# One-product causal mask for the maxima's scores, and idle TensorE products in three places of a one-core transformer kernel

## The chip, the core and the metric

The kernel runs on one core of one Trainium2 chip. The metric is device time in microseconds (us): the median of the runs of one compiled program, lower is better. Every time below comes from these runs or from one profiled execution.

## What is computed

The input is `x` of 4 batches, 64 channels, 128 time steps and 64 variables. Three layers follow one another, with a layer norm over channels ahead of the second and third.

```python
h = tok_ref(x, tok_W)                       # patches of 16, real FFT, product with W: 4 x 1024 tokens x 64
h = h + attn_ref(layernorm(h), ...)         # linear layer, conv over 4 taps, scan over 1024 tokens, batch norm
h = h + ffn_ref(layernorm(h), ...)          # attention, then 8 experts
# in ffn_ref
scores = einsum('bhtd,bhsd->bhts', q, k) / sqrt(16)     # 4 heads, 1024 x 1024 per head and batch
scores = where(causal, scores, -1e30)
att = softmax(scores, axis=-1)
x = x + (att @ v) @ wo.T
out = sum over the top 2 of 8 experts of weight * ((silu(flat @ w1.T) * (flat @ w3.T)) @ w2.T)
```

Layer 2 (`attn_ref`) normalises its result over all 4 x 1024 tokens (a batch norm), so nothing of layer 3 can begin before layer 2 is done for every token.

## The kernel before, in words

All five engines run programs of their own, in the order in which the code is written, and wait for one another at semaphores. Activations lie as channels (two batches of 64, so 128 partitions) by 1024 tokens; `p` is one of 2 pairs of batches and `c` one of 2 halves of 512 tokens.

**Layer 2** is a chain of `mixer_*` steps that passes between TensorE, VectorE and ScalarE. For the last piece (p = 1, c = 1): VectorE scans (L949, L953), makes states (L962, L964); TensorE runs `mixer_y` (a product over 32 rows, L1299 through the helper at L1270); VectorE gates (`mixer_gate`, L970); TensorE runs `mixer_out`; VectorE adds and sums (`mixer_sum`, L975); ScalarE squares (L718); VectorE reduces (L1013, L1015); TensorE averages over partitions (L1367) for the batch norm, and all later work hangs on that. `plain_part` (L1339) starts the next layer's centring early. `idle_products(count, bank)` (L1231) are products of a zero tile with itself, 128x128, whose results nobody reads; `HOLD_FOR` has their counts at six places, all on TensorE's queue. A product in plain f32 is two records in the profile.

**Layer 3, scores.** The softmax needs each row's maximum first. The 160 **units** (40 per batch, `max_units`) each compute the scores of one block of 128 queries with up to 512 keys, for one head or two; VectorE takes each unit's maximum (`find_max`, L1092). Q and K have their heads on two groups of 64 partitions, so a unit's products use 64 of the 128 rows of TensorE (`rows_of`), and the group changes from head to head. Units and some other pieces are **slots** that rotate through PSUM banks 0 to 2, so TensorE can be three slots ahead of VectorE (`free_slot`). 96 of the units contain a diagonal block, which gets a causal mask by a product (identity times a mask of 0 and -1e30, in bf16) ahead of the scores that accumulate on it. Because the scores use 64 rows, the mask is two products of 64 rows each: the first writes all 128 keys, the second the last 64 (L1473 to L1478). `turn` slots (L1456) transpose the finished maxima. `hold_clock(bank, count)` (L1392) are idle products of the identity with itself; 28 (`HOLD_SCORES`) stand ahead of the first unit (L1420), behind the last rotation products (L1399 to L1416) and ahead of the waits for the queries and keys.

**Layer 3, probabilities.** `prob_unit` (L1501) computes logits transposed into banks 3 to 6, ScalarE takes the exponential (L849), `pv_group` (L1517) sums the values. The table `ORDER` is TensorE's order of slots (s), probability units (p) and value sums (v); it begins with 23 slots, so the first probability unit stands behind slot 22. `values` (L1387) makes V from slots 2 to 9 (`VALUES_AT`).

**Experts** (`up`, `downs`, from about 250 us on) are not touched.

Of the kernel before, what the change touches and what calls it, by code (L numbers as in the profile page):

```python
# [24 lines left out]
BF16 = mybir.dt.bfloat16  # L25

P = 128
BATCH, CHAN, TIME, VARS = 4, 64, 128, 64
# [18 lines left out]
TURNS = DUOS * DTURNS  # L47
LATE_MOVES = (1,)
HOLD = 8
HOLD_FOR = (3, 6, 8, 2, 4, 6)  # L50
VALUES_AT, HOLD_SCORES = 2, 28
WARM = 12
EARLY_UPS = (6, 2, 1)
LAG = DTURNS + 2
# [99 lines left out]
def vit_tower(nc, x, tok_W, params_d, dft_d, rope_d, masks_d, w1_d, w3_d, w2_d, out):  # L154
# [12 lines left out]
    with ExitStack() as ctx:  # L167
        def sb(name, shape, dt=F32):
            return ctx.enter_context(nc.sbuf_tensor(name, shape, dt))
# [9 lines left out]
        early = sb("early", [P, 3 * XSLOT])  # L179
        work = sb("work", [P, 12 * TOK + 8])  # L180
        params = sb("params", [P, NPARAM])
        masks = sb("masks", [P, 4, P], BF16)
        spec = sb("spec", [P, PATCH, CHAN])
        H = sb("H", [P, PAIRS, TOK])
        mix = sb("mix", [P, PAIRS, TOK])
# [13 lines left out]
        def par(name, rows=slice(0, P)):  # L199
            a, w = cols[name]  # L200
            return params[rows, a:a + w]
# [123 lines left out]
        for i, slot in enumerate(slots):  # L325
            if slot[0] != "unit":
                n = next(n for n in range(NSTEP) if slots_until[n] > i)
# [899 lines left out]
        def _(pe):  # L1227
# [3 lines left out]
            def idle_products(count, bank=4):  # L1231

                for _ in range(count):
                    pe.matmul(ps[:, bank, 0:P], zeros[:, 0:P], zeros[:, 0:P], start=True, stop=True)
# [37 lines left out]
            def mixer_center(p, c):  # L1272
                pe.wait_ge(h_ready, 4 + p * (2 * c + 2))
                pe.wait_ge(h_moved, 4 + p * (2 * c + 2))
                one(bank_of(p, c, 0), par("center"), cut(H[:, p, :], c)).then_inc(centered, 1)

            def mixer_var(p, c):
                pe.wait_ge(sq_ready, 2 * p + c + 1)
                one(bank_of(p, c, 1), par("chan_mean"), cut(sq[p], c)).then_inc(var_ready, 1)

            def mixer_in(p, c):
                pe.wait_ge(hn_ready, 2 * p + c + 1)
                one(bank_of(p, c, 0), par("in_x"), cut(hn[p], c)).then_inc(xp_ready, 1)
                one(bank_of(p, c, 1), par("in_r"), cut(hn[p], c)).then_inc(res_ready, 1)
# [57 lines left out]
            mixer_center(1, 1)  # L1342
            idle_products(HOLD_FOR[0])
            mixer_var(1, 1)
            idle_products(HOLD_FOR[1])
            mixer_in(1, 1)
            mixer_y(1, 0)
            idle_products(HOLD_FOR[2])
            mixer_ssm(1, 1)
# [4 lines left out]
            pe.wait_ge(shift_ready, 1)  # L1354
            idle_products(HOLD_FOR[3], 5)
            mixer_y(1, 1)
# [5 lines left out]
            plain_part(3)  # L1362
            idle_products(HOLD_FOR[4], 2)

            pe.wait_ge(tot_ready, 2)
            pe.wait_ge(vtot_ready, 1)
            pe.matmul(ps[:, 5, 0:2], par("bn_mean"), both, start=True, stop=True).then_inc(bnmean_ready, 1)  # L1367
            idle_products(HOLD_FOR[5], 2)

# [3 lines left out]
            for u in range(UNITS):  # L1373
                pe.matmul(ps[:, norm_banks[u], :], scaled_center, cut(mix[:, u // 2, :], u % 2),
                          start=False, stop=True).then_inc(centered2, 1)
# [5 lines left out]
            def values(u, part):  # L1381

                for j in (2 * part, 2 * part + 1):
                    for half in range(2):
                        hrows = slice(CHAN * half, CHAN * (half + 1))
                        t0 = HALF * (u % 2) + P * j
                        mm = pe.matmul(ps[:, value_banks[half], P * u + 32 * j:P * u + 32 * (j + 1)],  # L1387
                                       hr[u // 2][hrows, t0:t0 + P], par("wv", hrows), start=True, stop=True)
                        if (u, j) == (UNITS - 1, 3):
                            mm.then_inc(v_ready, 1)  # L1390
# [28 lines left out]
            pe.wait_ge(masks_in, 16)  # L1419
            hold_clock(1, HOLD_SCORES)  # L1420
            pe.wait_ge(rot_taken, 10)
            ident_of, mask_ts = (masks[:, 2 * i:2 * i + 2, :] for i in range(2))

            def rows_of(g):

# [18 lines left out]
            def max_slot(slot):  # L1444

                kind, b, i = slots[slot]
                bank = slot % 3
                if slot >= 3:
                    free_slot(slot - 3)
                if kind == "turn":  # L1450
                    pe.wait_ge(negmax_ready, 2 * b + 2)
                    if b == 0:
                        pe.wait_ge(ident_ready, 1)
                    half = HALVES[b][1]
                    for j in range(4):
                        mm = pe.matmul(ps[0:2 * HEADS, bank, P * j:P * (j + 1)],  # L1456
                                       negmax[:, half, j].rearrange("p h part -> p (h part)"), ident_r[:],
                                       start=True, stop=True)
                    mm.then_inc(max_turned, 1)
                    return  # L1460
                if kind != "unit":
                    chain(kind, b, i, bank)
                    return
                if unit_order.index((b, i)) in first_unit:
                    pe.wait_ge(keys_in[b], 16 * 3)
                    pe.wait_ge(queries_in[b], 16 * 3 * HEADS // KV)
                tb, s0, ns, heads = units[i]
                nh = len(heads)
                rows = rows_of(heads[0] % 2)
                diag = s0 + ns == tb + 1  # L1470
                if diag:
                    at = ps[:, bank, 0:nh * ns * P].rearrange("p (h s) -> p h s", h=nh)[:, :, (ns - 1) * P:]
                    for part in range(2):  # L1473
                        keys = slice(CHAN * part, P)
                        pe.matmul(at[:, :, keys], ident_of[rows, part, :],  # L1475
                                  mask_ts[rows, part, keys].rearrange("p (h s) -> p h s", h=1)
                                  .broadcast_to([CHAN, nh, P - CHAN * part]),
                                  start=part == 0, stop=False, skip_group_check=True)  # L1478
                for n, h in enumerate(heads):
                    at = n * ns * P  # L1480
                    mm = pe.matmul(ps[:, bank, at:at + ns * P], QT[rows, b, h // 2, P * tb:P * (tb + 1)],  # L1481
                                   KT[rows, b, P * s0:P * (s0 + ns)], start=not diag, stop=True, skip_group_check=diag)
                mm.then_inc(scores_ready, 1)
# [122 lines left out]
            for at, (kind, n) in enumerate(pe_work):  # L1606
                if len(pe_work) - at in EARLY_UPS:
                    begin(EARLY_UPS.index(len(pe_work) - at))
                if kind == "slot":
                    max_slot(n)  # L1610
                    if VALUES_AT <= n < VALUES_AT + 2 * UNITS:
                        values(*divmod(n - VALUES_AT, 2))
                elif kind == "prob":
                    prob_unit(n)
                else:
                    pv_group(n)
# [41 lines left out]
            for side, turn in pieces:  # L1658
                for blk in range(4):
                    pe.matmul(ps[:, blk, 0:P], acc[b % 2][:, side, P * blk:P * (blk + 1)], turn,  # L1660
                              start=side == 0, stop=False)
# [19 lines left out]
def _constants():  # L1681

    k = np.arange(PATCH)
    f = np.arange(NFREQ)[:, None]
    ang = 2.0 * np.pi * f * k / PATCH
    dft = np.concatenate([np.cos(ang), -np.sin(ang)], 0) / np.sqrt(PATCH)
    dft = np.kron(np.eye(OGRP), dft)
    inv_freq = 1.0 / 10000.0 ** (np.arange(0, HD, 2, dtype=np.float32) / HD)
    freqs = np.outer(np.arange(TOK, dtype=np.float32), inv_freq)
    emb = np.concatenate([freqs, freqs], axis=-1).astype(np.float32)  # L1690
    sign = np.where(np.arange(HD) < HD // 2, -1.0, 1.0)[:, None]
    rope = np.stack([np.tile(np.cos(emb).T, (P // HD, 1)), np.tile(sign * np.sin(emb).T, (P // HD, 1))])
    i = np.arange(P)
    masks = [np.eye(P), np.where(i[None, :] > i[:, None], NEG, 0.0)]
    split = [np.tile(m[CHAN * part:CHAN * (part + 1)], (2, 1)) for m in masks for part in range(2)]
    masks = np.stack(split)
    eye64 = np.eye(CHAN)
    chan_mean = _pair_diag(np.full((CHAN, CHAN), 1.0 / CHAN))
    den_sel = np.zeros((P, P))
    for h in range(HEADS):  # L1700
        den_sel[32 * h + HD, 32 * h:32 * h + 32] = 1.0
    return {"dft": dft, "rope": rope, "masks": masks, "center": np.eye(P) - chan_mean, "chan_mean": chan_mean,
            "bn_mean": np.tile(eye64, (2, 2)) / (BATCH * TOK), "den_sel": den_sel, "ident": np.eye(P),
            "swap": np.roll(np.eye(P), CHAN, 0),
            "expert_id": np.tile(np.arange(EXPERTS) - float(EXPERTS), (P, 1)),
            "eps5": np.full((P, 1), EPS_LN), "eps6": np.full((P, 1), EPS_RMS), "eps56": np.full((P, 1), EPS_LN * EPS_RMS)}
# [82 lines left out]
```

## Time and profile before

| | |
|---|---|
| runs of before | 410.49, 411.1 and 415.04 us, median 411.1 |
| the profiled execution | 410.55 us, of it 408.8 us from first to last instruction |
| TensorE (PE) busy | 379.3 us, 93% |
| VectorE (DVE) busy | 267.6 us, 65% |
| ScalarE (ACT) busy | 216.1 us, 53% |
| mean granted TensorE clock | 0.957 |

TensorE's clock has two levels, 2.4 GHz (granted clock 1.0) and 1.2 GHz (0.5). A mean between them says for how much of a stretch each was granted. The busy time of PE is no measure of its peak, as products are pipelined; what counts in each stage is which wait ends last.

### The profile page before, as it was taken

What the parts mean: (1) busy time and instruction counts of PE and PEld (TensorE: products, weight loads), DVE (VectorE), ACT (ScalarE), POOL (GpSimd) and SP (SyncE); (2) the same over time, 40 slices, a digit from 0 to 9 for tenths busy, and PEclk for the clock granted to TensorE, in tenths of its full rate; (3) what the DMA queues carried; (4) which work ended last, traced back from release to release, by engine and by line L of the source; (5) the groups of instructions that cost most, each with busy time, mean ns of one, the idle gap of its engine ahead of it and who ended that gap; (6) DMA issues with size and microseconds to landing.
All of it is one profiled execution on the core that took longest, in us unless ns stands there. A gap on an engine that the chain in (4) does not pass through costs nothing. (4 is left out here: it accounts for less than half of the span.)

```text
span 408.8 us, 7426 instructions
## 1 busy us (share of the span) xinstructions
PE 379.3 (93%) x2850; PEld 207.1 (51%) x2850; DVE 267.6 (65%) x466; ACT 216.1 (53%) x331; POOL 128.5 (31%) x109
## 2 busy tenths in 40 slices
PE   7989997889699999999999989899898999999996
PEld 7744344435278643645434434354464554664654
DVE  0025677641887979798798694367597775576571
ACT  1127423526733424777777888694756353454350
POOL 1009961000255111130353274311345162072070
PEclk9999999969999579799999999899999999999999
DMA  7980000300053581000000004645209116700101
GB/s 256 434 351 2 2 2 0 103 1 1 0 148 86 124 212 44 13 3 14 2 16 2 14 15 84 144 151 183 94 0 199 34 32 200 213 3 1 27 2 26
DMA packets 15518, 33.10 MB, mean 81 GB/s; under 512 B 7084, under 2 KB 7340, under 8 KB 14972
## 3 DMA queue, kind: packets, MB, share of 16 engines
q1 hardware_dynamic: 11592, 30.47, 24.9%
q10 hardware_dynamic: 3892, 2.17, 1.8%
q8 instruction: 23, 0.38, 0.4%
q14 instruction: 11, 0.09, 0.1%
HBM read 21.35 MB, written 1.18 MB: 55 GB/s over the span
## 5 line engine op out<-in xcount | busy, mean ns | idle before, releaser
L1092 DVE TENSOR_REDUCE small<-ps 128x1 f32<-128x512 f32 (+3 forms) x160 | 91.7, 631 | 18.4 <-PE ps L1481 17.6
L849 ACT ACTIVATE early<-ps 128x1024 f32<-128x1024 f32 (+3 forms) x96 | 74.3, 809 | 37.0 <-PE ps L1501 35.7
L883 ACT ACTIVATE early<-ps 128x512 f32<-128x512 f32 x96 | 56.5, 599 | 61.2 <-PE ps L1557 54.9
L1557 PE MATMUL ps<-QT,KT 64*128 64x512 f32 x384 | 70.2, 410 | 1.9 <-ACT early L883 1.9
L1481 PE MATMUL ps<-KT,QT 64*128 64x512 f32 (+3 forms) x192 | 62.0, 449 | 0.2
L1270 PE MATMUL ps<-work,params 128*128 128x512 f32 (+2 forms) x104 | 46.5, 643 | 9.2 <-DVE work L964 3.1
L1557 PEld LDWEIGHTS ps<-QT,KT 64*128 64x128 f32 x384 | 38.3, 184 | 26.8 <-issue 17.5
L1501 PE MATMUL ps<-QT,KT 64*128 64x512 f32 (+3 forms) x192 | 49.3, 414 | 1.9 <-ACT early L849 1.6
L565 POOL TENSOR_SCALAR_AFFINE_SELECT early<-early 128x512 f32<-128x512 f32 x32 | 20.5, 641 | 92.8 <-ACT early L849 92.8
L1517 PE MATMUL ps<-early 128*32 128x512 f32 (+3 forms) x384 | 44.0, 539 | 0.3 <-ACT work L820 0.3
L1217 DVE TENSOR_TENSOR work<-early,ps 128x512 f32<-128x512 f32 x48 | 31.4, 684 | 12.8 <-ACT early L883 10.2
L1557 PE MATMUL ps<-QT,kparts 64*128 64x512 f32 x192 | 39.1, 389 | 0.0
L1481 PEld LDWEIGHTS ps<-KT,QT 64*128 64x128 f32 x192 | 31.8, 207 | 13.7 <-DVE small L1092 12.1
L1206 DVE TENSOR_TENSOR work<-ps,early 128x512 f32<-128x512 f32 x32 | 20.6, 686 | 25.9 <-PE ps L1634 25.9
L1501 PEld LDWEIGHTS ps<-QT,KT 64*128 64x128 f32 x192 | 25.3, 203 | 22.9 <-ACT early L849 16.7
L1270 PEld LDWEIGHTS ps<-work,params 128*128 128x128 f32 (+2 forms) x104 | 14.6, 179 | 31.8 <-issue 14.4
L1264 PE MATMUL ps<-early,spec 64*64 64x256 f32 x512 | 29.9, 380 | 0.0
L1475 PE MATMUL ps<-masks 64*128 64x128 bf16 (+2 forms) x192 | 24.9, 229 | 2.1 <-DVE small L1092 1.3
L610 POOL TENSOR_TENSOR work<-work 128x512 f32<-128x512 f32 x8 | 10.3, 1292 | 50.8 <-DVE work L1206 50.2
L1264 PEld LDWEIGHTS ps<-early,spec 64*64 64x64 f32 x512 | 18.6, 133 | 13.8 <-issue 6.9
L540 POOL TENSOR_TENSOR work<-work 128x512 f32<-128x512 f32 x6 | 8.3, 1398 | 49.3 <-DVE work L1055 49.3
L613 POOL TENSOR_TENSOR work<-work 128x512 f32<-128x512 f32 x14 | 18.1, 1291 | 16.2 <-DVE work L1206 15.0
(190 smaller groups left out, 596.0 us busy)
## 6 DMA issues: line engine op xcount, KB each, us to landing
early<-routing_weights SPq DMA_DIRECT2D x64, 128.0 KB, 3.2
early<-in_x SPq DMA_DIRECT2D x2, 2304.0 KB, 17.0
early<-in_x SPq DMA_DIRECT2D x2, 2048.0 KB, 13.6
QT<-high SPq DMA_DIRECT2D x16, 128.0 KB, 2.6
QT<-high SPq DMA_DIRECT2D x8, 256.0 KB, 4.8
QT<-low SPq DMA_DIRECT2D x8, 256.0 KB, 5.4
KT<-kparts SPq DMA_DIRECT2D x12, 128.0 KB, 2.8
work<-in_rope SPq DMA_DIRECT2D x2, 512.0 KB, 4.2
```

What stands on the lines that cost most here:

```text
L849: act.activation(PT[:, G % 4, 2 * a:2 * a + 2, 0:w], ps[:, bank:bank + 2, 0:w], ACT.Exp, scale=float(HD) ** -0.5).then_inc(probs_ready, 1)
L883: act.activation(silu1[:, n % 4, :], ps[:, n % 3, :], ACT.Silu).then_inc(silu_ready, 1)
L1092: dve.tensor_reduce(dst, src, AX.X, ALU.max).then_inc(maxed, 1)
L1206: dve.tensor_tensor(gated_y[u % 2][:, side, :], ps[:, 6 + side, :], gates[:, b % 2, 2 * q + side, :], ALU.mult).then_inc(gy_ready, 1)
L1217: dve.tensor_tensor(hid[n % len(hid)], silu1[:, n % 4, :], ps[:, 3 + n % 3, :], ALU.mult).then_inc(hid_ready, 1)
L1264: mm = pe.matmul(ps[CHAN * q:CHAN * (q + 1), 2 * g + half, 0:256], spec[rows, r, :], moving, start=r == 0, stop=r == PATCH - 1)
L1270: return pe.matmul(ps[rows, bank, :], lhsT, rhs, start=True, stop=True)
L1475: pe.matmul(at[:, :, keys], ident_of[rows, part, :], mask_ts[rows, part, keys].rearrange("p (h s) -> p h s", h=1) .broadcast_to([CHAN, nh, ...
L1481: mm = pe.matmul(ps[:, bank, at:at + ns * P], QT[rows, b, h // 2, P * tb:P * (tb + 1)], KT[rows, b, P * s0:P * (s0 + ns)], start=not diag, ...
L1501: mm = pe.matmul(ps[:, bank + g, 0:t1 - t0], KT[rows_of(g), b, P * j:P * (j + 1)], QT[rows_of(g), b, a, t0:t1], start=True, stop=True)
L1517: mm = pe.matmul(ps[32 * h:32 * h + 32, 7, t0 - HALF * half:HALF], V[:, b, j, h % 2, :], PT[:, G % 4, h, 0:t1 - t0], start=(j == 0), stop= ...
L1557: return pe.matmul(ps[:, bank, :], w[rows, q, i, :], cut(t[b], c)[rows], start=term == 0, stop=term == 2)
```

## The change

1. `idle_products(HOLD_FOR[3], 5)`, which stands behind two `plain_part` products and a wait for `shift_ready`, and ahead of `mixer_y(1, 1)`, issues 12 products instead of 2.
2. `HOLD_SCORES` goes from 28 to 24.
3. Behind each of the slots 10 to 22 stands one `hold_clock(4, 1)`: 13 idle products of 128x128, into a PSUM bank that nothing else uses until the first probability unit.
4. The mask of a diagonal block is one product over all 128 rows, with a full 128x128 identity and a 128x128 mask; the `masks` tile and its input shrink from 4 to 2 squares. The scores that accumulate on it still use 64 rows.

```diff
-HOLD_FOR = (3, 6, 8, 2, 4, 6)
-VALUES_AT, HOLD_SCORES = 2, 28
+HOLD_FOR = (3, 6, 8, 12, 4, 6)
+VALUES_AT, HOLD_SCORES = 2, 24
+HOLD_SLOTS = range(10, 23)
...
-        masks = sb("masks", [P, 4, P], BF16)
+        masks = sb("masks", [P, 2, P], BF16)
...
-            ident_of, mask_ts = (masks[:, 2 * i:2 * i + 2, :] for i in range(2))
+            ident_b, mask_t = masks[:, 0, :], masks[:, 1, :]
...
-                    for part in range(2):
-                        keys = slice(CHAN * part, P)
-                        pe.matmul(at[:, :, keys], ident_of[rows, part, :],
-                                  mask_ts[rows, part, keys].rearrange("p (h s) -> p h s", h=1)
-                                  .broadcast_to([CHAN, nh, P - CHAN * part]),
-                                  start=part == 0, stop=False, skip_group_check=True)
+                    pe.matmul(at, ident_b, mask_t.rearrange("p (h s) -> p h s", h=1).broadcast_to([P, nh, P]),
+                              start=True, stop=False, skip_group_check=True)
...
                     max_slot(n)
                     if VALUES_AT <= n < VALUES_AT + 2 * UNITS:
                         values(*divmod(n - VALUES_AT, 2))
+                    if n in HOLD_SLOTS:
+                        hold_clock(4, 1)
```

The order of TensorE's queue shows two of the places. Around `mixer_y(1, 1)` it was, before (L1270 is a product of the chain, L1339 a `plain_part`, L1234 idle products, L1367 the average for the batch norm):

```order
L1270 MATMUL ps<-mix,params 128x512 x2
L1339 MATMUL ps<-H,params 128x512 x2
L1234 MATMUL ps<-work 128x128 x2
L1270 MATMUL ps<-work,params 128x512 x3
L1339 MATMUL ps<-H,params 128x512 x2
L1234 MATMUL ps<-work 128x128 x4
L1367 MATMUL ps<-small,params 128x2
```

and in the changed kernel, whose lines are numbered one higher here:

```order
L1271 MATMUL ps<-mix,params 128x512 x2
L1340 MATMUL ps<-H,params 128x512 x2
L1235 MATMUL ps<-work 128x128 x12
L1271 MATMUL ps<-work,params 128x512 x3
L1340 MATMUL ps<-H,params 128x512 x2
L1235 MATMUL ps<-work 128x128 x4
L1368 MATMUL ps<-small,params 128x2
```

Nothing has moved; ten idle products are added ahead of the three products of the chain.

TensorE's queue at slots 11 to 14 was, before (two masks, then the scores of one unit; the last row is the first `turn`):

```order
L1475 MATMUL ps<-masks 128x128
L1475 MATMUL ps<-masks 128x64
L1481 MATMUL ps<-KT,QT 128x512
L1475 MATMUL ps<-masks 128x256
L1475 MATMUL ps<-masks 128x2x64
L1481 MATMUL ps<-KT,QT 128x128 x2
L1475 MATMUL ps<-masks 128x256
L1475 MATMUL ps<-masks 128x2x64
L1481 MATMUL ps<-KT,QT 128x128 x2
L1456 MATMUL ps<-ident_r,negmax 8x128 x4
```

The same slots in the changed kernel (L1474 is the mask, L1478 the scores, L1457 the turn, L1396 the idle product):

```order
L1474 MATMUL ps<-masks 128x128
L1478 MATMUL ps<-KT,QT 128x512
L1396 MATMUL ps<-params 128x128
L1474 MATMUL ps<-masks 128x256
L1478 MATMUL ps<-KT,QT 128x128 x2
L1396 MATMUL ps<-params 128x128
L1474 MATMUL ps<-masks 128x256
L1478 MATMUL ps<-KT,QT 128x128 x2
L1396 MATMUL ps<-params 128x128
L1457 MATMUL ps<-ident_r,negmax 8x128 x4
L1396 MATMUL ps<-params 128x128
```

Each unit has lost one mask product and has an idle product behind it, and the turn has one too.

## Rows read from the trace of the kernel before

**Rows 1.** Page: busy time and share; the granted clock in 40 slices.

```profile
PE 379.3 (93%) x2850; PEld 207.1 (51%) x2850; DVE 267.6 (65%) x466; ACT 216.1 (53%) x331; POOL 128.5 (31%) x109
PEclk9999999969999579799999999899999999999999
```

**Rows 2.** Windows: start:end length, busy PE PEld DVE ACT POOL, clock, DMA.

```profile
80.20:83.60 3.40, 0.49 (x5) 0.29 (x3) 3.26 (x5) 2.60 (x4) 0.00 (x0) 1.00 0.14 58
83.60:87.00 3.40, 3.23 (x4) 1.21 (x5) 1.50 (x3) 0.00 (x0) 0.00 (x0) 0.50 0.01 2
```

**Rows 3.** Timeline of TensorE, 80 to 96 us: start, length, what.

```profile
80.08 0.61 PE L1234 MATMUL ps<-work 128*128 128x128 f32 x4
83.77 5.78 PE L1270 MATMUL ps<-work,params 32*128 32x512 f32 x6 [3.08 <-DVE work L964]
89.34 2.43 PE L1339 MATMUL ps<-H,params 128*128 128x512 f32 x4
92.50 0.28 PE L1367 MATMUL ps<-small,params 128*128 128x2 f32 x2
```

**Rows 4.** Timelines of VectorE, TensorE and ScalarE, 84 to 96 us.

```profile
85.87 0.69 DVE L970 TENSOR_TENSOR work<-ps,work 128x512 f32<-128x512 f32 x1 [1.44 <-PE ps L1270]
89.59 0.75 DVE L975 SCALAR_TENSOR_TENSOR mix<-ps,params,mix 128x512 f32<-128x512 f32 x1 [0.95 <-PE ps L1270]
91.22 0.16 DVE L1015 TENSOR_REDUCE small<-small 128x1 f32<-128x3 f32 x1 [0.69 <-ACT work L718]
94.74 3.68 PE L1374 MATMUL ps<-mix,spec 128*128 128x512 f32 x8
95.97 1.47 ACT L728 ACTIVATE work<-ps,small 128x512 f32<-128x512 f32 x2 [1.97 <-PE ps L1374]
```

**Rows 5.** Timeline of all engines, 118 to 152 us, around the first unit.

```profile
117.76 5.63 PE L1395 MATMUL ps<-params 128*128 128x128 f32 x49
117.77 1.89 SPq L406 DMA_DIRECT2D KT<-kparts  x3
117.87 5.33 PEld L1395 LDWEIGHTS ps<-params 128*128 128x128 f32 x47
123.93 6.58 DVE L1092 TENSOR_REDUCE small<-ps 128x2 f32<-128x256 f32 x12 [1.10 <-PE ps L1481]
```

**Rows 6.** Line L406 between 105 and 140 us: issue to landing.

```profile
DMA to landing us min/median/max: 2.6/2.8/3.7
```

**Rows 7.** Windows around the second low stretch, columns as in rows 2.

```profile
128.00:131.40 3.40, 2.82 (x34) 2.08 (x32) 3.22 (x8) 1.23 (x4) 0.76 (x1) 1.00 0.00 0
131.40:134.80 3.40, 3.19 (x21) 2.47 (x20) 2.61 (x7) 0.59 (x1) 0.00 (x0) 0.50 0.13 20
```

**Rows 8.** Timeline of VectorE, 130 to 149 us.

```profile
132.59 5.78 DVE L1092 TENSOR_REDUCE small<-ps 128x2 f32<-128x512 f32 x10 [0.79 <-PE ps L1481]
140.31 5.48 DVE L1092 TENSOR_REDUCE small<-ps 128x1 f32<-128x512 f32 x9 [0.29 <-PE ps L1481]
147.46 1.29 DVE L1092 TENSOR_REDUCE small<-ps 128x1 f32<-128x512 f32 x2 [1.67 <-PE ps L1481]
```

**Rows 9.** Timeline of TensorE, 136 to 172 us: value sums, a probability unit, masks, scores.

```profile
144.77 1.93 PE L1517 MATMUL ps<-early 128*32 128x512 f32 x8
...
153.14 0.26 PE L1475 MATMUL ps<-masks 64*128 64x128 bf16 x2
153.24 0.41 PE L1481 MATMUL ps<-KT,QT 64*128 64x384 f32 x1
...
157.33 1.07 PE L1517 MATMUL ps<-early 128*32 128x512 f32 x8 [0.34 <-ACT work L820]
...
171.25 0.39 PE L1501 MATMUL ps<-QT,KT 64*128 64x512 f32 x1
171.25 0.34 PE L1475 MATMUL ps<-masks 64*128 64x256 bf16 x2
```

**Rows 10.** Waits of the whole span: who for whom, us, times, longest.

```profile
DVE small L1092 <- PE ps L1481: 17.6, 28, 1.7
```

More of the change, by code:

```diff
@@ L1694, in _constants @@
     masks = [np.eye(P), np.where(i[None, :] > i[:, None], NEG, 0.0)]
-    split = [np.tile(m[CHAN * part:CHAN * (part + 1)], (2, 1)) for m in masks for part in range(2)]
-    masks = np.stack(split)
+    masks = np.stack(masks)
     eye64 = np.eye(CHAN)
```

## The prediction, written before the changed kernel ran

> **What bounds the kernel now.** I read four views. The page first: no engine is near full except TensorE, and its clock has low slices, above all the ninth, the fourteenth, the fifteenth and the seventeenth of 40 [rows 1]. A low slice matters only where something waits for TensorE. So I took windows around the low slices, then timelines of TensorE and of the engine that waits, then the waits.
>
> First low stretch. From 80.2 to 83.6 us TensorE is busy for 0.49 of 3.4 us at clock 1.0; the next window has clock 0.50, and TensorE is busy in nearly all of it [rows 2]. The timeline says why it was empty: its queue ran four records of idle products, to 80.69, then waited 3.08 us for VectorE's states at L964, the end of the scan [rows 3]. That is a serial chain, with nothing beside it that could hide TensorE: VectorE waits 1.44 us for `mixer_y(1, 1)` and 0.95 us for `mixer_out` [rows 4]. Behind these products TensorE's own queue sets the end: it runs `plain_part` and idle products without a gap until L1367 at 92.50 [rows 3], although VectorE had its last input ready at 91.22 + 0.16 = 91.4 [rows 4].
>
> Second low stretch. From 123.93 on VectorE takes maxima without a gap, 12 in 6.58 us [rows 5]. The window from 128 is at 1.0 and the next one at 0.50 [rows 7]; before the clock fell TensorE had been doing scores over 64 of its rows, with waits for VectorE. In the low stretch VectorE is still mostly full: it waits 0.79, 0.29 and 1.67 us for scores [rows 8]. So there TensorE at half clock has cost at most these 2.75 us, and the largest wait lies behind a value sum, which takes 1.93 us at low clock and 1.07 at high [rows 9].
>
> **The change, part by part.**
>
> *Twelve idle products instead of two.* Idle products have a fixed pitch at full clock: 49 records in 5.63 us, less 0.28 for the last, over 48 steps is 0.112 us a record, 0.223 a product [rows 5]. Twelve take 2.7 us: from 80.08 to about 82.8. TensorE is free again 0.9 us before the states arrive at 83.77 [rows 3], so they cost nothing; the cover is VectorE's scan. Without that cover, each product more than about 16 would delay the chain by 0.22 us. What they may give is the clock. In the stretch from 117.76 to 123.39 TensorE does nothing but such products [rows 5], and the clock stays at 1.0 through slice 12 of the page (112 to 123 us) [rows 1]. I take it that it does so here too. Then the chain runs at 2.4 GHz. A product of 512 columns, issued on an idle engine, reaches its reader in 95.97 - 94.74 = 1.23 us at full clock, and in 85.87 - 83.77 = 2.10 us at half [rows 3, 4]. A product is two records; eight take 3.68 us at full clock [rows 4], 0.46 each with the last one's tail, so for a product in a row I take 0.86 us. So:
> - gate at 83.77 + 1.23 = 85.00, done at 85.69 (before: 86.56) [rows 4];
> - `mixer_out(1, 1)` from 85.75, its sum from 86.98 instead of 89.59 [rows 4]: 2.6 us;
> - square and reduce keep their durations: input for L1367 ready at 91.4 - 2.6 = 88.8;
> - TensorE's queue: 85.75 + 3 x 0.86 (one product and two `plain_part`) + 4 x 0.22 = 89.2. This is later than 88.8, so it decides: L1367 at 89.2 instead of 92.50.
>
> That is 3.3 us, and all that follows waits for it. Bounds: 0 if the clock falls all the same, 3.7 if the reduce decided.
>
> *24 instead of 28 idle products ahead of the scores.* They are on the path: the first maximum waits 1.10 us for TensorE, whose queue holds nothing else ahead of it [rows 5]. Four products are 8 x 0.112 = 0.9 us. What is late next is the keys: their third transfer is issued at about 119.1 (three in 1.89 us) [rows 5] and lands 2.6 to 3.7 us later [rows 6], 121.7 to 122.8; the first unit would come at 123.3 - 0.9 = 122.4. I take 0.9; bounds 0.5 and 0.9.
>
> *13 idle products behind slots 10 to 22.* Each takes 0.22 us of TensorE at full clock. VectorE needs 5.48 / 9 = 0.61 us for a maximum [rows 8]; scores and mask of a unit take TensorE some 0.3 us, so they fit into what TensorE waits for a bank anyway: no cost. They may carry the high clock past 131.4, through slot 22. But behind slot 22 stand some 15 units and 8 probability units, all over 64 rows, before the first value sum, with no idle product; these are the same kinds of work as those before the old fall. I expect the clock to fall there, only later, and the value sums to be slow as before. Then of VectorE's waits [rows 8] the 1.67 stays and about half of 0.79 + 0.29 goes, 0.6 us. Bounds: 0, and 2.75 if it never falls.
>
> *One mask of 128 rows instead of two of 64.* 96 products go. The rest is one bf16 product of 128 or 256 columns and its load, for which no row exists; the nearest is L1475 over 64 rows. From its first mask to the scores a unit takes 153.24 - 153.14 = 0.10 us [rows 9], of which I let half go with one of the two: 96 x 0.05 = 4.8 us of TensorE. Against that, a mask on one group of rows can now start beside a product on the other, as at 171.25, where both rows begin at the same time [rows 9]; one over all rows cannot, and waits for a stream of up to 0.2 us. In the timeline from 169.6 to 171.5 that row is one unit of five: 96 / 5 x 0.2 = 3.8 us. Either counts only where VectorE waits for scores, which is 28 of 160 maxima [rows 10]. So +0.8 and -0.7: I take 0, with 5 us either way as bounds that would need every unit to be on the path.
>
> The Trainium skill, TensorE: Matmul & The Clock Gate, section on packing small matmuls ("The mechanism"), says that a weight load overlaps a running product only when their row groups differ; that rule speaks against a mask that occupies all row groups, since its load and the next one would stand alone. The rows speak otherwise: 47 loads of 128 rows run from 117.87 to 123.20, all beside the products [rows 5]. By the rule the sum would lose 96 loads.
>
> **Sum**, against the profiled execution: 410.55 - 3.3 - 0.9 - 0.6 - 0 = 405.75 us. It lies 0.55 under the median of the runs before (411.1), and nothing says on which side a new median falls; I give 405.8.
>
> **The rivals.**
> 1. *The high clock holds to the value sums.* Then VectorE's wait of 1.67 us goes as well, and the rest of 0.79 + 0.29: 2.1 us more, 403.7. For it: at slot 23 the probability units add work that the old stretch before the fall did not have. Against it: they too use 64 rows, and VectorE's pace keeps TensorE waiting.
> 2. *The first stretch gives little in the median.* The profiled execution is one; the clock could have stayed high there in other runs of before, or falls in the changed kernel behind the idle products, as `mixer_y` uses 32 rows. Then 3.3 goes: 409.1. Against it: three products and two `plain_part` follow closely.
> 3. *Low stretches move.* Everything behind 83.77 comes 4 us earlier, and the slices from 163 and from 255 us are low as well [rows 1]. A new low stretch over value sums costs what the second one did, 1.67 + 0.29 = 2 us: 407.8.
> 4. *The idle products don't hold the clock, and stand in TensorE's way.* The first stretch gives nothing. In the window from 131.4 TensorE at half clock is busy for 3.19 of 3.4 us [rows 7], so an idle product of 2 x 0.22 = 0.45 us has no room: eight of them behind slots 15 to 22 add 3.6 - 0.2 x 2 = 3.2 us. 410.55 - 0.9 + 3.2 = 412.9, slower than before. It decides as soon as the clock is low from slot 15 on. Against it: rows 5 with rows 1, as above.
>
> *No effect at all* would need rival 2 with the keys landing late: it is in the 409.
>
> By a rule of the same page of the Trainium skill (section "Why this matters for your kernels"), it is idle gaps between bursts that lower the clock, and continuous work keeps it high. For the first stretch the rule and the trace agree: the gap of 3.08 us [rows 3] stands ahead of the fall. By that rule nothing would lower it between slot 23 and the value sums, where TensorE has no long gap, and rival 1 would be the outcome, 403.7.
>
> **How the numbers follow.** Forecast 0.44; rival 1 0.18, as the work behind slot 22 is like that before the old fall; rival 2 0.17; rival 3 0.15; rival 4 and what is like it 0.06. The range goes from 402.8 (rival 1 with 0.9 us of mask gain) to 409.6 (rival 2 with 0.5 of the keys): what is outside is rival 4 and the far ends of the mask, less than 2 in 10. A change of under 1% (407.0 to 415.2 us) is about what a measurement of this kernel can't tell from none. Faster: forecast and rival 1, some of 3: 0.66. Within 1%: 0.31. Slower 0.03.
>
> **What would show it.** Clock 1.0 from 80 to 93 us less the gains, and L1368 at 89.2: the first step. First maximum at 123.93 - 3.3 - 0.9 = 119.7: the second. Clock 1.0 through slot 22 and 0.5 over the first value sums, 1.9 us long: the third; 1.07 us there means rival 1. VectorE's waits for scores still near 17 us for the mask. Wrong is the forecast if L1368 is after 91, if VectorE waits in slots 15 to 22, or if new low slices stand behind 150 us.

## The result and the profile after

The changed kernel takes 448.4 us (median of 3 runs, 445.3 to 450.2) where the kernel before takes 411.1 us. The ratio is 1.086, with a 95% interval of 1.079 to 1.093: the change makes the kernel slower, by some 37 us (35 by the ratio), where the forecast was 5.3 us faster and its range ended at 409.6. Ratios and intervals, here and below, leave out the slow executions, those over 1.5% above the fastest of their kernel; medians keep them, so the two can differ by a few us. The profiled execution of after took 448.41 us, that of before 410.55.

Where it went is seen by putting the same marks of both traces side by side (us from the start of the span):

| mark | before | after | difference |
|---|---|---|---|
| product of the last scan's chain, L1367 (after L1368) | 92.50 | 88.98 | -3.5 |
| first maximum | 123.93 | 119.48 | -4.5 |
| first probability unit | 135.60 | 149.01 | +13.4 |
| last mask product | 242.8 | 280.4 | +37.6 |
| first expert product | 259.8 | 297.6 | +37.8 |

Up to the first maximum all is as forecast. From there to the last mask 42 us are lost, and behind it nothing more. The page of after shows TensorE busier by 43 us, though it has 58 instructions fewer, and its clock low in more slices than before [rows 1]:

```profile
PE 422.7 (95%) x2792; PEld 223.7 (50%) x2792; DVE 271.7 (61%) x466; ACT 217.0 (49%) x331; POOL 128.9 (29%) x109
PEclk9999999999955579999959559989999999999999
```

The windows of after over the scan's end and behind the first maxima (columns as in [rows 2]):

```profile
80.20:83.60 3.40, 2.55 (x23) 2.36 (x22) 3.26 (x5) 2.35 (x3) 0.00 (x0) 1.00 0.05 22
83.60:87.00 3.40, 3.40 (x8) 1.36 (x9) 2.44 (x5) 0.49 (x1) 0.00 (x0) 1.00 0.01 2
...
124.50:127.90 3.40, 3.40 (x26) 2.89 (x24) 1.62 (x3) 0.00 (x0) 0.72 (x1) 0.50 0.00 0
```

The chain now keeps 1.00, where before had 0.50. But the clock falls at 124.5 us where before's fell at 131.4 [rows 7]; that is 5.0 us behind the first maximum instead of 7.5, and it fell while TensorE's records stood without a gap. In all, the clock is at 0.5 for some 72 us of after and 35 us of before (the mean granted clock is 0.920 and 0.957).

The timeline of TensorE through the chain, which answers to [rows 3] (24 records are the twelve idle products):

```profile
79.81 2.84 PE L1235 MATMUL ps<-work 128*128 128x128 f32 x24
83.50 3.04 PE L1271 MATMUL ps<-work,params 32*128 32x512 f32 x6 [0.85 <-DVE work L965]
86.37 1.88 PE L1340 MATMUL ps<-H,params 128*128 128x512 f32 x4
88.98 0.28 PE L1368 MATMUL ps<-small,params 128*128 128x2 f32 x2
```

And the timeline of TensorE over the first of the units with one head, all at full clock; L1474 is the new mask, L1478 the scores, L1388 (L1387 before) the 64-row products that make the values:

```profile
121.98 0.23 PE L1474 MATMUL ps<-masks 128*128 128x128 bf16 x1
122.14 0.44 PE L1478 MATMUL ps<-KT,QT 64*128 64x384 f32 x1
122.15 0.79 PE L1388 MATMUL ps<-params,work 64*128 64x32 f32 x8
122.87 0.23 PE L1474 MATMUL ps<-masks 128*128 128x128 bf16 x1
123.03 0.44 PE L1478 MATMUL ps<-KT,QT 64*128 64x384 f32 x1
123.03 0.80 PE L1388 MATMUL ps<-params,work 64*128 64x32 f32 x8
123.77 0.23 PE L1474 MATMUL ps<-masks 128*128 128x128 bf16 x1
```

A unit every 0.90 us. VectorE needs 0.56 for its maximum and waits for the rest (0.34 us). From mask to scores there are 0.16 us, though the mask's 128 columns stream in about 0.05: masks of 128 and 256 columns differ by that in their duration (0.23 and 0.28 us), and two scores products of 256 columns take 0.50 us where one takes 0.38. These differences are used below as the time of a stream, some 0.11 us for 256 columns (an estimate); the rest of a duration is taken as a fixed tail. In before the same units come every 0.44 to 0.71 us, 0.58 on the mean of four, which is the pace of VectorE: the two masks, the scores and the products for the values follow each other without a stop, and some start within 0.05 us of each other:

```profile
125.01 0.22 PE L1475 MATMUL ps<-masks 64*128 64x128 bf16 x1
125.05 0.27 PE L1387 MATMUL ps<-params,work 64*128 64x32 f32 x1
125.06 0.19 PE L1475 MATMUL ps<-masks 64*128 64x64 bf16 x1
125.09 0.42 PE L1481 MATMUL ps<-KT,QT 64*128 64x384 f32 x1
125.16 0.72 PE L1387 MATMUL ps<-params,work 64*128 64x32 f32 x9
```

Later, at half clock and with idle products (L1396) in the row, after has a unit every 1.45 us:

```profile
141.43 0.31 PE L1474 MATMUL ps<-masks 128*128 128x128 bf16 x1
141.67 0.69 PE L1478 MATMUL ps<-KT,QT 64*128 64x384 f32 x1
142.29 0.80 PE L1396 MATMUL ps<-params 128*128 128x128 f32 x2
142.88 0.31 PE L1474 MATMUL ps<-masks 128*128 128x128 bf16 x1
```

VectorE's side of that stretch, a maximum of 0.56 us and a wait longer than it, and the waits of after for TensorE (sum, count, longest; before had 17.6 for the maxima [rows 10] and 35.7 for ScalarE's line L849):

```profile
142.40 0.56 DVE L1093 TENSOR_REDUCE small<-ps 128x1 f32<-128x384 f32 x1 [0.89 <-PE ps L1478]
```

```profile
ACT early L850 <- PE ps L1498: 64.4, 48, 12.9
DVE small L1093 <- PE ps L1478: 52.1, 69, 2.9
...
PEld ps L1474 <- issue: 9.2, 30, 0.8
```

So in this stage TensorE has become the bound. Two causes can be read into these rows: a change from 128 rows to 64 and back costs something on TensorE, or the earlier fall of the clock costs it all. The mask, the idle products behind slots and the earlier start all changed at once, so the traces alone don't say which of them.

### The profile page after: what moved, and what is told of

It reads as the page before. It is cut to its first block and busy times, and to the rows that moved or that the text cites. A ratio compares the mean times of both kernels' runs of the same rounds, so it can differ in the third digit from the quotient of the medians.

```text
span 446.7 us, 7310 instructions
## 1 busy us (share of the span) xinstructions
PE 422.7 (95%) x2792; PEld 223.7 (50%) x2792; DVE 271.7 (61%) x466; ACT 217.0 (49%) x331; POOL 128.9 (29%) x109
## 5 line engine op out<-in xcount | busy, mean ns | idle before, releaser
L1093 DVE TENSOR_REDUCE small<-ps 128x1 f32<-128x512 f32 (+3 forms) x160 | 96.3, 633 | 53.9 <-PE ps L1478 52.1
L1478 PE MATMUL ps<-KT,QT 64*128 64x512 f32 (+3 forms) x192 | 77.6, 482 | 0.2
L1498 PE MATMUL ps<-QT,KT 64*128 64x512 f32 (+3 forms) x192 | 53.0, 440 | 1.7 <-ACT early L850 1.6
L1271 PE MATMUL ps<-work,params 128*128 128x512 f32 (+2 forms) x104 | 45.4, 641 | 7.0 <-DVE work L931 2.3
L1554 PEld LDWEIGHTS ps<-QT,KT 64*128 64x128 f32 x384 | 37.9, 184 | 26.9 <-issue 17.5
L1478 PEld LDWEIGHTS ps<-KT,QT 64*128 64x128 f32 x192 | 36.0, 214 | 24.8 <-DVE small L1093 10.2
L1514 PE MATMUL ps<-early 128*32 128x512 f32 (+3 forms) x384 | 46.9, 572 | 0.4 <-ACT work L821 0.4
L1498 PEld LDWEIGHTS ps<-QT,KT 64*128 64x128 f32 x192 | 26.7, 212 | 26.4 <-ACT early L850 13.3
L1474 PE MATMUL ps<-masks 128*128 128x128 bf16 (+1 forms) x96 | 26.0, 271 | 0.2 <-DVE small L1093 0.2
```

Of the source, the lines that this page charges most:

```text
L1093: dve.tensor_reduce(dst, src, AX.X, ALU.max).then_inc(maxed, 1)
L1271: return pe.matmul(ps[rows, bank, :], lhsT, rhs, start=True, stop=True)
L1474: pe.matmul(at, ident_b, mask_t.rearrange("p (h s) -> p h s", h=1).broadcast_to([P, nh, P]), start=True, stop=False, skip_group_check=True)
L1498: mm = pe.matmul(ps[:, bank + g, 0:t1 - t0], KT[rows_of(g), b, P * j:P * (j + 1)], QT[rows_of(g), b, a, t0:t1], start=True, stop=True)
L1514: mm = pe.matmul(ps[32 * h:32 * h + 32, 7, t0 - HALF * half:HALF], V[:, b, j, h % 2, :], PT[:, G % 4, h, 0:t1 - t0], start=(j == 0), stop= ...
L1554: return pe.matmul(ps[:, bank, :], w[rows, q, i, :], cut(t[b], c)[rows], start=term == 0, stop=term == 2)
```

## The experiments

"Before" ran beside each of them: 412.7, 412.6 and 412.6 us in the three groups (runs 1 to 4, 5 to 8, 9 to 11). All edits are stated against the kernel before.

**1. The mask alone.** The one-product mask; 2, 28 and no idle products behind slots.

```diff
-                    for part in range(2):
-                        ...
+                    pe.matmul(at, ident_b, mask_t.rearrange("p (h s) -> p h s", h=1).broadcast_to([P, nh, P]),
+                              start=True, stop=False, skip_group_check=True)
```

> The kernel before with the one-product mask alone; the idle products are as before (2, 28, none in slots). Theory S (switch): where TensorE goes from a product over 64 rows to one over 128, or back, the weights can't be loaded beside the product that runs and each switch costs about 0.1 us at full clock and 0.3 at half; with 192 more of them in the scores, and the clock lower from TensorE's idle bits, this has most of the 37 us and the 4 that the chain gave back: 440 to 447 us. Rival I (idle products): the 13 idle products in the slots made the loss; then this is 409 to 413 us.

Measured 452.0 us, ratio 1.091 (1.080 to 1.101): +39.3 us by medians, +37 by the ratio. The mask alone makes the whole loss, and more of it than the 440 to 447 us that were expected. The waits of this kernel:

```profile
DVE small L1093 <- PE ps L1478: 45.1, 67, 2.9
PEld ps L1474 <- issue: 9.6, 32, 0.8
```

In its timeline at full clock, far behind the stretch with the products for the values, the mask of 256 columns takes 0.22 us to the scores and the scores (two of 256 columns) 0.43 to the next mask:

```profile
201.77 0.28 PE L1474 MATMUL ps<-masks 128*128 128x256 bf16 x1
201.99 0.50 PE L1478 MATMUL ps<-KT,QT 64*128 64x256 f32 x2
202.42 0.28 PE L1474 MATMUL ps<-masks 128*128 128x256 bf16 x1
```

Streams of 256 and of 512 columns are 0.11 and 0.22 of that: 0.11 us are left over on the way to the scores, 0.21 on the way back. With 96 masks there are some 192 such changes, and 37 / 192 is 0.19 us for each, what the clock does included.

**2. All the idle products, without the mask.** 12, 24 and the 13 slots; the mask stays in two parts of 64 rows.

```diff
-HOLD_FOR = (3, 6, 8, 2, 4, 6)
-VALUES_AT, HOLD_SCORES = 2, 28
+HOLD_FOR = (3, 6, 8, 12, 4, 6)
+VALUES_AT, HOLD_SCORES = 2, 24
+HOLD_SLOTS = range(10, 23)
```

> The kernel before with all three edits of idle products (12, 24, 13 behind slots) and the two-part mask over 64 rows. Theory S: -4.2 us from the first two, and 13 idle products of 128 rows between products of 64 rows cost 2.6 us at full clock to 7 at half: 409.5 to 414 us. Rival I: the slots alone make over 30 us, so 440 us or more.

Measured 413.4 us, 1.002 (0.997 to 1.006): no difference, where these parts alone were to give 4.8 us by the prediction. Something in them costs about as much as the rest gives.

**3. The chain and the start alone.** 12 and 24, none behind slots, the old mask.

> The kernel before with 12 idle products ahead of the last chain products and 24 ahead of the scores, nothing in the slots, two-part mask. Both theories: the clock stays at 1.0 through the chain (3.3 us) and the first maximum comes another 0.9 us earlier: 411.1 - 4.2 = 406.9 us, 405 to 409. If the first low stretch was chance in the profiled run of before, about 410.

Measured 406.5 us, 0.987 (0.982 to 0.992): 6.2 us faster by medians, 5.4 by the ratio. This is the version that beats both kernels, and what was lost in run 2 is in the slots. Its profiled execution took 411.26 us, 4.8 more than the median, with a low stretch ahead of the chain (74.4 to 77.8 us), and its first maximum is at 124.31, so it does not show the gain. What it does show is the start: that maximum waits 0.22 us where before waited 1.10 [rows 5], and VectorE's waits for scores are 14.1 us in 25:

```profile
124.31 4.04 DVE L1092 TENSOR_REDUCE small<-ps 128x2 f32<-128x256 f32 x8 [0.22 <-PE ps L1481]
```

**4. The slots alone.** 13 idle products of 128 rows behind slots 10 to 22.

```diff
+                    if n in range(10, 23):
+                        hold_clock(4, 1)
```

> The kernel before with only the 13 idle products behind slots 10 to 22. Theory S: two switches and 0.22 us each on a queue with 0.3 us of slack per unit at full clock: 411.1 + 2.6 = 413.7 us if the clock holds through them, up to 418 if it falls. That they hold the clock and cost nothing (the step of the prediction) gives 410.5; rival I gives over 440.

Measured 416.8 us, 1.007 (1.003 to 1.011): 4.1 us slower by medians, 2.9 by the ratio. The windows show that the idle products do what the forecast said of them: the clock is 1.00 from 131.4 on, where before had 0.50 [rows 7], falls at 144.3, and is low over the first value sums.

```profile
131.40:134.80 3.40, 3.40 (x26) 2.61 (x24) 1.78 (x4) 0.59 (x1) 0.00 (x0) 1.00 0.01 2
...
144.50:147.90 3.40, 3.40 (x15) 2.06 (x11) 3.32 (x7) 2.01 (x4) 0.69 (x2) 0.50 0.42 93
```

But even at full clock TensorE is busy in all of the 3.4 us. Its timeline there:

```profile
138.42 0.48 PE L1481 MATMUL ps<-KT,QT 64*128 64x512 f32 x1
138.82 0.49 PE L1395 MATMUL ps<-params 128*128 128x128 f32 x2
139.24 0.26 PE L1475 MATMUL ps<-masks 64*128 64x128 bf16 x2
```

From scores to the idle product 0.40 us (its 512 columns stream in 0.22), from the idle product to the next mask 0.42 (two records of 0.112 are 0.22). The product occupies TensorE for 0.42 + 0.18 = 0.60 us, not 0.22: again some 0.2 us on each side, here with the old mask. 13 x 0.60 = 7.8 us of TensorE, of which 3 to 4 were seen in the time. The weight load of the idle product waits for nothing that the profile names:

```profile
137.04 0.30 PEld L1395 LDWEIGHTS ps<-params 128*128 128x128 f32 x2 [0.19 <-issue]
```

**5. The mask product issued twice.** As run 1, with the full-row mask in the row two times (the second writes over the first).

```diff
+                    for _ in range(2):
+                        pe.matmul(at, ident_b, mask_t. ...
```

> The mask-only kernel with the full-row mask product issued twice in a row (the second writes the same values again). It adds 96 products of 128 rows and no switch between 64 and 128 rows. Theory S (the switch costs): the second one's weights load beside the first, so 96 x 0.05 to 0.11 us of stream and at half clock twice that: 5 to 12 us over e1 (452), so 457 to 464. Theory P (every product over 128 rows amid the scores costs some 0.4 us by itself, as its weights are wide or its type differs): 96 x 0.4 = 38 us over e1, about 490.

Measured 446.8 us, 1.084 (1.075 to 1.092), where 457 to 464 us was expected if the change of rows costs and 490 if every product of 128 rows does: 96 more products of 128 rows with their loads cost nothing that can be told from run 1. The timeline of all engines has both loads beside the products, and the scores 0.22 us behind the first one's start:

```profile
129.51 0.11 PEld L1475 LDWEIGHTS ps<-masks 128*128 128x128 bf16 x2
129.51 0.28 PE L1475 MATMUL ps<-masks 128*128 128x128 bf16 x2
129.73 0.68 PE L1479 MATMUL ps<-KT,QT 64*128 64x384 f32 x1
```

With one mask the scores start 0.16 us behind it (after, 122.87 to 123.03), so the second product takes some 0.06 us of TensorE, 6 us in all; run 5 was at half clock for 18 us less than run 1 in the profiled executions, which may hide that. But nothing near 0.4 us a product is there. So it is not the load of 128 rows that costs, nor the product: it is the change to it and back.

**6. The slots with idle products of 64 rows.** As run 4, but the 13 products use half the rows, as their neighbours do (and write bank 5 instead of 4, which is as unused).

```diff
+                    if n in range(10, 23):
+                        hold_half(5, 1)   # pe.matmul of ident[0:64] by ident[0:64]
```

> The kernel before with 13 idle products of 64 rows (64x128 of the identity, into bank 5) behind slots 10 to 22, against e4, which has 13 of 128 rows. Theory S: no switch, and half of them can run beside scores on the other 64 rows, so nothing is added to TensorE that VectorE waits for; the clock falls about where it fell before: 411 to 413.5 us. Theory C (it is the added work or its stream, whatever its rows): as e4, 416 to 417.

Measured 413.1 us, 1.001 (0.996 to 1.005), 3.7 us under run 4 by medians; the two intervals just overlap, but the timelines are plain. From mask to mask there are 0.46 us where run 4 has 0.86 (135.73 to 136.60 and on), as L1400, the idle product of half the rows, starts right beside its neighbours:

```profile
138.44 0.25 PE L1480 MATMUL ps<-masks 64*128 64x128 bf16 x2
138.53 0.42 PE L1486 MATMUL ps<-KT,QT 64*128 64x384 f32 x1
138.79 0.38 PE L1400 MATMUL ps<-params 64*128 64x128 f32 x2
138.90 0.26 PE L1480 MATMUL ps<-masks 64*128 64x128 bf16 x2
```

The cost is gone with the change of rows. In its profiled execution the clock stayed at 1.0 to 146.4, 17.7 us behind the first maximum, where run 4 had 20.2 and before 7.5; so half-row products held it nearly as long, and gained nothing all the same.

**7. Masks, scores and logits over the same rows.** As run 1, and scores and logits also over all 128 rows. Each product then sums two heads, so the numbers are others; instructions and columns are the same. From the first mask on, only the products for the values (L1388) and the experts still use 64 rows.

```diff
-                    mm = pe.matmul(..., QT[rows, b, h // 2, ...], KT[rows, b, ...], ...)
+                    mm = pe.matmul(..., QT[:, b, h // 2, ...], KT[:, b, ...], ...)
```

> The mask-only kernel with scores and probability logits as products over all 128 rows. Its numbers are wrong, since each product then sums two heads; counts, columns and waits are the same. Now masks, scores and logits are all 128 rows high, so masks make no switch, but no two products can run beside each other on different row groups. Theory S: most of the 40 us goes, 411 to 422. Theory O (what was lost is the overlap of the two row groups, not the switch): it stays at 445 or more, as even less can overlap.

Measured 424.1 us, 1.027 (1.021 to 1.032), just outside the 411 to 422 us that were expected: some 26 of the 37 us of run 1 are gone, and the clock is low for some 18 us instead of 76. The timeline has 0.04 us from mask to scores, where after has 0.16, and the load of the scores runs beside the mask's product:

```profile
125.61 0.23 PE L1474 MATMUL ps<-masks 128*128 128x128 bf16 x1
125.61 0.20 PEld L1478 LDWEIGHTS ps<-KT,QT 128*128 128x128 f32 x1
125.65 0.42 PE L1478 MATMUL ps<-KT,QT 128*128 128x384 f32 x1
```

VectorE's waits for scores are 27.8 us in 41, where run 1 has 45.1 in 67.

The change from bf16 to f32 is still there between mask and scores, so it is not the change of type that stops TensorE. The 11 us that are left have another cause. Here no two logits or scores can run on different halves of the rows at once; that is the likeliest, but it was not tried apart.

One more row of this run matters. The value sums use all 128 rows as their neighbours now do, but 32 of the 128 columns, and they stop all the same (timeline of the weight loads):

```profile
159.75 0.16 PEld L1514 LDWEIGHTS ps<-early 128*32 128x32 f32 x8 [0.24 <-issue]
```

So a change of the columns in use shows the same wait as a change of rows. The mask has 128 columns like its neighbours, so there the rows alone differ.

**8. The new mask in the two-head units alone.** 32 of the 96 masks are of this kind, so 64 changes of rows instead of 192.

```diff
+                    if nh == 2:
+                        pe.matmul(at, ident_b, mask_t. ...
+                    for part in range(2 if nh == 1 else 0):
```

> The kernel before with the one-product mask in the 32 diagonal units that hold two heads, and the two-part mask in the 64 others. Theory S with the switch as price of each: a third of the 40 us if they add up, 424 us; less if the slack of VectorE's pace takes the first part of it (two-head units of one block are short): 414 to 426. If the loss comes from one stretch where the clock falls, all (450) or nothing (412).

Measured 422.0 us, 1.020 (1.012 to 1.029): +9.4 us by medians, +8 by the ratio, 0.13 to 0.15 us for each of 64 changes. A part of the masks makes a part of the loss, and not all or nothing.

**9. Twelve idle products ahead of the chain alone.**

> The kernel before with only the 12 idle products ahead of the last chain products. By the prediction's first term 3.3 us of the 6.2 that e3 gained over before: 412.6 - 3.3 = 409.3 us, if the first low stretch came in most runs of before; about 411.5 if it came in half of them.

Measured 409.4 us, 0.991 (0.988 to 0.995): -3.2 us. Its L1367 starts 3.2 us sooner than at 92.50 [rows 3]:

```profile
89.33 0.28 PE L1367 MATMUL ps<-small,params 128*128 128x2 f32 x2
```

**10. 24 instead of 28 alone.**

> The kernel before with only 24 instead of 28 idle products ahead of the scores. By the second term 0.9 us: 411.7 us, at the edge of what five rounds tell.

Measured 410.1 us, 0.994 (0.991 to 0.998): -2.4 us, with an interval from 0.9 to 3.9. In the profiled execution the first maximum is at 123.07, 0.9 us sooner, and the last mask at 239.75, 3.1 sooner; the low stretches that before had at 162.1 and at 261.1 are not there.

**11. Run 3 with four idle products behind slot 14.** Slot 14 is a turn, whose products already use 128 rows, so these four add no change of rows but only 0.9 us of stream.

```diff
+                    if n == 14:
+                        hold_clock(4, 4)
```

> e3 with 4 idle products of 128 rows behind slot 14, the turn, whose transposes are already over 128 rows; so they add no switch, only 0.9 us of stream on a queue that then waits for VectorE for 0.3 to 0.6 us. If they carry the clock past the second low stretch at that price: 405 to 406 us. If they only move it, as the 13 did in e4: 406.5 to 407.5.

Measured 409.3 us, 0.992 (0.988 to 0.995), where 405 to 407.5 us was expected. It is 2.8 us behind run 3 by medians, but the two intervals overlap; a gain over run 3 is not shown. In its profiled execution the clock fell at 133.1 (scores of 512 columns take 0.48 us at 132.64 and 0.77 at 133.10), 11.9 us behind the first maximum, where run 3's fell after 8.1: the bundle did not carry it as far as the 13 did. Why not is open.

## Why the prediction was wrong

Its first two terms held, the third had its price wrong, and the fourth, called nothing, is the result. By the ratios the mask alone is +37.4, the chain and the start -5.4, the slots +2.9: together +34.9, and the change measures +35.4. So close a fit is partly chance: run 1 is known to 4 us either way, and run 2 lies 3.1 us above the sum of runs 3 and 4.

- **Twelve idle products instead of two: right.** Forecast -3.3, measured -3.2 (run 9) and 3.5 at L1368 in after. The clock was 1.00 over the chain.
- **24 instead of 28: right in sign.** Forecast -0.9, measured -2.4, with 0.9 at the edge of the interval. The first maximum came at 119.48, forecast 119.7. How the median gets more than the 0.9 is open; run 10's profile, with two low stretches fewer, shows one way.
- **13 idle products behind slots 10 to 22: wrong in price.** "so they fit into what TensorE waits for a bank anyway: no cost" stood on 0.22 us a product. Each is a change to 128 rows and back and takes 0.60 us, and the time went up by 3 to 4 us (run 4); of 64 rows they cost nothing (run 6). About the clock it was right only where the old mask stayed: in run 4 it held past slot 22 and fell before the value sums, as written, and VectorE's wait behind the value sum stayed (1.68 us). In the changed kernel it fell at 124.5, ahead of the first of the 13 (130.46). The 0.6 us that was to come of it is too small for these medians; run 6, without the price, is level with before.
- **One mask of 128 rows: this step failed.** "So +0.8 and -0.7: I take 0, with 5 us either way as bounds that would need every unit to be on the path." It counted the mask's stream and its load, and the row groups it occupies. It left out that TensorE stops between a product over 128 rows and one over 64. 96 masks of 128 rows among scores of 64 are some 192 such changes, at 0.1 to 0.2 us each at full clock. Then the second half of the step fell too: "Either counts only where VectorE waits for scores, which is 28 of 160 maxima." With some 0.3 us more in a unit, TensorE at 0.90 us a unit is slower than VectorE at 0.56 to 0.61: 28 waits became 69, and 17.6 us of them 52.1. A price that is small only because an engine has slack must be checked against that slack. The 5 us either way fell with it: they counted the whole of 4.8 us of products, and a price per change was not in them.

In the range one sum is slightly off: rival 2 with 0.5 for the keys is 410.55 - 0.5 - 0.6 = 409.45 and not 409.6. Nothing hangs on it.

**The inference behind it** was from the 47 loads of 128 rows beside products of 128 rows [rows 5], which were taken to clear every load of 128 rows. They show only what equal neighbours do; run 5 shows that as well (a second equal product adds 0.06 us in the row). None of those rows had a product of 64 rows as its neighbour. The Trainium skill, TensorE: Matmul & The Clock Gate ("The mechanism"), says a load overlaps a running product only when the row groups differ. For equal products of 128 rows the runs do not agree (0.11 us a record, loads beside them); for a 128-row product behind one of 64 rows they do (its load waits 0.19 us for "issue" in run 4). The rule was set aside for the whole step where the rows set it aside for half of it. The Trainium skill, TensorEngine Tiling (Array Packing), "Key Properties", states the step that was missing: "Changing tiling mode (not just tile) drains the TensorE". Here that would be the change between products over 64 rows and over 128. The runs agree: +37 us with some 192 changes, +8 with 64, +11 with none at the masks but no overlap of the two halves either, and most of the 3 to 4 us of the slots gone with theirs.

**The trace of before had a hint of it**, in the rows around a probability unit. Timeline of TensorE, then its weight loads, in the kernel before:

```profile
158.33 0.49 PE L1481 MATMUL ps<-KT,QT 64*128 64x512 f32 x1
158.75 0.40 PE L1456 MATMUL ps<-ident_r,negmax 128*8 128x128 f32 x4
```

```profile
157.30 0.19 PEld L1517 LDWEIGHTS ps<-early 128*32 128x32 f32 x8 [0.62 <-issue]
158.75 0.21 PEld L1456 LDWEIGHTS ps<-ident_r,negmax 128*8 128x8 f32 x4 [0.24 <-issue]
```

Scores over 64 rows, 0.22 us of stream, and the next product, over 128 rows, comes 0.42 later; its load waits 0.24 us for "issue", that is for nothing that the profile names. That is a price of some 0.2 us that the sum did not have. It does not separate rows from columns, though: the turn also goes from 128 columns to 8, and the value sums above it to 32, and run 7 has 0.24 us for a change of columns alone.

**The clock.** Rival 4 had the place (idle products in TensorE's way) and the sign of run 4, but as its condition a low clock, which run 4 did not need: it paid at 1.00. In after the clock did fall sooner, and a unit then takes 1.45 us.

How much of the loss goes with the clock can be estimated from executions of one and the same kernel, as the mean granted clock gives the time at half clock. Of before, those at 0.957 (35 us at half clock) took 410.2 to 412.7 us and those at 0.945 (45 us) 415.0 to 415.8: some 0.4 us of time for each us at half clock. Run 1 took 448.4 us at 0.915 (76 us) and 454.8 at 0.891 (99 us): 0.3. The profiled execution of run 1 was at half clock for 41 us more than that of before, and took 38 us longer. By this estimate 12 to 16 of these go with the clock. The 21 to 26 that remain are 0.11 to 0.13 us for each change; the rows at full clock show 0.11 and up to 0.21. Run 7 had 58 us less of half clock than run 1, worth 17 to 23 of the 24 us between their profiled executions; so its time alone does not show that the stops are gone, its rows do (0.04 us from mask to scores).

The clock is not the first cause: at full clock a unit already takes 0.90 us instead of 0.58. In run 7 it fell at the same point as in run 1 (128.1 us) but rose again at 138.3 instead of 158.8. That the stops are what kept it low in run 1 fits this, but is not shown.

## What to carry to other kernels

Before a product on TensorE is made taller or shorter than its neighbours, count how many times the number of rows in use changes in the stream, and take for each the 0.1 to 0.2 us that it cost here: fewer instructions with more changes can be much slower, and an idle product should have the rows of the work around it. Take that price from a place in the trace where two kinds already follow each other: the start of the second less the stream of the first, and a weight load that waits for "issue". Look that nothing else, such as the columns in use, changes there too. And where a cost is set to nothing because an engine waits anyway, compare its new pitch with that of the engine it feeds, unit by unit.

## What the runs showed of the hardware

- The price of a change of rows is paid per change and not per product: 96 extra products of 128 rows right behind their like cost nothing that the time shows (446.8 against 452.0 us), where 64 changes cost 8 to 9 us.
- At full clock a bf16 mask of 128 rows and the f32 scores of 64 behind it start 0.16 us apart; with both over 128 rows it is 0.04.
- A change of the columns in use, at equal rows, shows a wait too: 0.24 us for "issue" at a value sum of 32 columns behind scores of 128 (run 7).
- The granted clock fell to 0.5 at 124.5 us in after, though TensorE's records stood without a gap from 121.1 on.
- 13 single products, spread over as many slots, held the clock for 20.2 us behind the first maximum when of 128 rows and for 17.7 when of 64, where before had 7.5; four in one bundle at slot 14 held it for 11.9. Each figure is from one execution.
